# Start of the main loop of a two-layer graph kernel: a row sum moved to step 1, two residuals reordered

### What does this kernel compute?

```python
h = relu(layernorm(x))                                   # h0
x = x + (adj @ (h @ W + b)) / adj.sum(-1, keepdims=True)  # layer 0
h = relu(layernorm(x))                                   # h1
q, k, v = h @ Wq.T + bq, h @ Wk.T + bk, h @ Wv.T + bv
w = adj * exp(q @ k.T)
x = x + (w / w.sum(2, keepdims=True)) @ v                # layer 1
```

### What does the change do?

Four edits. ScalarE's row sum of batch 1, tile 0, which stood ahead of the last h0 of the prologue and the first exponential, goes to the end of step 1, and the load that reuses its buffer moves with it in the queue of SyncE. VectorE's residual of h0 tile 3 of batch 1 goes from ahead of the first product to behind it and two transposes. GpSimd's residual of adjacency tile 19 goes from behind the first weights' residual to ahead of it.

```diff
-SUMS_FIRST = {1: [], 2: [(1, 1)]}
+SUMS_FIRST = {1: [(1, 0)], 2: [(1, 1)]}
...
             load_rows(6)
-            load_nat(1, 2)
...
                     if t in (7, 15) and b + 1 < B:
                         rstd_x1(b + 1, 1 if t == 7 else 3)
+                    if b == 0 and t == 0:
+                        adj_lo(19)
                     w = weight_buf(b, t)
                     pool.wait_ge(p_hi_ready, nth(TILES, b, t))
                     pool.tensor_tensor(lo[:, w], pf[:, t % 2], hi[:, w],
                                        ALU.subtract).then_inc(p_lo_ready, 1)
                     if t in (4, 10) and b + 2 < B:
                         rstd_x(b + 2, 0 if t == 4 else 1)
-                    if b == 0 and t == 0:
-                        adj_lo(19)
...
             h0_relu(1, 3)
-            row_sums(1, 0)
             h0_relu(1, 4)
...
             layer0_end(0, 3)
-            h0_split(1, 3)
...
                     if b == 0 and t == 0:
+                        h0_split(1, 3)
                         h0_split(1, 4)
```

### What does the profiler show before the change?

How to read it: one execution, slowest core, us unless ns; L and a number is a source line. 1 busy time by engine, 2 the same in 40 slices (tenths; PEclk the granted TensorE clock), 3 DMA queues, 4 the chain that set the end, 5 groups by cost and what they waited for, 6 DMA issues and landing times.

```text
span 715.5 us, 12497 instructions
## 1 busy us (share of the span) xinstructions
PE 699.8 (98%) x4230; PEld 621.5 (87%) x4230; DVE 454.1 (63%) x1132; ACT 475.4 (66%) x864; POOL 461.9 (65%) x429
## 2 busy tenths in 40 slices
PE   5998999999999999999999999999999999999997
PEld 5886988989988898888988888898888989888897
DVE  6997666756766666665766756676666754735432
ACT  5678767676766667676676676767776676745443
POOL 5968676676666766576676666766677575653443
PEclk9999999999999999999999999999999999999999
DMA  9996655066542466344662555425755145300101
GB/s 227 251 214 149 175 126 142 31 148 148 148 118 58 120 148 179 87 102 116 155 159 60 118 146 146 127 56 124 188 131 140 38 116 121 85 5 1 30 24 36
DMA packets 99711, 83.93 MB, mean 117 GB/s; under 512 B 8768, under 2 KB 91968, under 8 KB 99648
## 3 DMA queue, kind: packets, MB, share of 16 engines
q1 hardware_dynamic: 98464, 82.35, 47.1%
q10 hardware_dynamic: 1184, 0.79, 0.4%
HBM read 74.71 MB, written 8.39 MB: 116 GB/s over the span
## 4 chain that ended last, share of the span: by engine, by line
PE 89%; ACT 1%; DVE 1%; issue 1%; POOL 0%; DVEq 0%; ACTq 0%
PE att L937 8%; PE att L935 8%; PE att L936 8%; PE agg L935 8%; PE agg L937 8%; PE agg L936 8%; PE bank_s L935 7%; PE bank_s L937 7%; PE bank_s L936 7%; PE bank_t L935 6%; PE bank_t L937 6%; PE bank_t L936 6%; PE bank_t L1113 2%; ACT h L535 0%; DVE xs L739 0%
## 5 line engine op out<-in xcount | busy, mean ns | idle before, releaser
L467 POOL TENSOR_TENSOR lo<-pf,hi 128x512 fp32r<-128x512 f32 x128 | 166.1, 1297 | 186.8 <-ACT hi L640 186.6
L401 POOL TENSOR_TENSOR lo<-a_t,hi 128x512 fp32r<-128x512 f32 x124 | 160.5, 1296 | 6.0 <-ACT hi L508 4.9
L907 DVE TENSOR_TENSOR pf<-bank_s,a_t 128x512 f32<-128x512 f32 x118 | 81.3, 689 | 103.9 <-ACT bank_s L627 103.3
L937 PE MATMUL att<-v_hi,lo 128*128 128x258 f32 x512 | 144.4, 282 | 0.0
L935 PE MATMUL att<-v_hi,hi 128*128 128x258 f32 x512 | 144.2, 282 | 0.0
L936 PE MATMUL att<-v_lo,hi 128*128 128x256 f32 x512 | 144.1, 281 | 0.0
L627 ACT ACTIVATE bank_s<-bank_s,gk 128x512 f32<-128x512 f32 x118 | 77.9, 660 | 87.8 <-PE bank_s L937 86.6
L640 ACT ACTIVATE hi<-pf 128x512 fp32r<-128x512 f32 x128 | 80.8, 631 | 65.2 <-DVE pf L907 61.5
L936 PEld LDWEIGHTS att<-v_lo,hi 128*128 128x128 f32 x512 | 96.5, 189 | 4.3
L935 PEld LDWEIGHTS att<-v_hi,hi 128*128 128x128 f32 x512 | 96.3, 188 | 4.3
L937 PEld LDWEIGHTS att<-v_hi,lo 128*128 128x128 f32 x512 | 96.7, 189 | 0.0
(11 more groups left out here) (181 smaller groups left out, 1456.5 us busy)
## 6 DMA issues: line engine op xcount, KB each, us to landing
rows<-in_adj_dram SPq DMA_DIRECT2D x124, 256.0 KB, 4.7
nat<-in_adj_dram SPq DMA_DIRECT2D x240, 128.0 KB, 2.7
xs<-in_x_dram SPq DMA_DIRECT2D x60, 128.0 KB, 4.0
out_dram<-xs SPq DMA_DIRECT2D x60, 128.0 KB, 2.4
rows<-in_adj_dram SPq DMA_DIRECT2D x6, 128.0 KB, 3.7
xs<-in_x_dram SPq DMA_DIRECT2D x4, 64.0 KB, 2.7
xs<-in_x_dram ACTq DMA_DIRECT2D x4, 64.0 KB, 2.9
rows<-in_adj_dram ACTq DMA_DIRECT2D x2, 128.0 KB, 3.5
```

The source lines that it names most:

```text
L401: pool.tensor_tensor(lo[:, adj_buf(n)], a_t[:, n % RING], hi[:, adj_buf(n)], ALU.subtract).then_inc(a_lo_ready, 1)
L467: pool.tensor_tensor(lo[:, w], pf[:, t % 2], hi[:, w], ALU.subtract).then_inc(p_lo_ready, 1)
L907: dve.tensor_tensor(pf[:, t % 2], score_bank(b, t), a_t[:, (TILES * b + t) % RING], ALU.mult).then_inc(p_ready, 1)
L937: return pe.matmul(dst, l_lo, r_hi, start=False, stop=stop)
```

### How long did it take before?

| | before |
|---|---|
| median of 3 runs | 717.6 us (717.48 to 717.82) |
| the profiled execution: time, span | 717.26 us, 715.5 us |
| PE, DVE, ACT, POOL busy | 98%, 63%, 66%, 65% |
| PE busy in 60 to 70 us | 8.72 of 10 us |
| PE busy in 70 to 80, 80 to 90, 90 to 100 us | 10.00 of 10 us each |
| a row sum (ACT, L502), mean | 1045 ns |
| a weights' residual (POOL, L467), mean | 1297 ns |

### Faster or slower?

About level: a run takes 0.16% less time than it did.

| | before | after |
|---|---|---|
| median of 21 runs each | 717.57 us | 716.38 us |
| ratio, 95% interval | | 0.9984 (0.9978 to 0.9990) |
| the profiled execution: span | 715.5 us | 714.5 us |
| PE busy in 60 to 70 us | 8.72 of 10 us | 9.36 of 10 us |
| PE busy in 70 to 80, 80 to 90, 90 to 100 us | 10.00 each | 10.00 each |

The kernel is 1.2 us faster by the medians, 0.16%; by the interval, 0.7 to 1.6 us.

What follows compares the result with a forecast made beforehand. TensorE, busy 98% of the span, was taken to bound the kernel. A gain of 0.94 us in all, less some 0.15 us for the row sum, made 0.8 us, or 716.8 us, range 716.2 to 717.6.

Steps and rivals of the forecast that it cites:

- TensorE's three gaps: Near the change: 1.46 us ahead of the second scores, 0.61 ahead of a transpose, 0.61 ahead of tile 19's aggregation.
- the rival of the prediction: Steps 1 to 3: ScalarE 1.2 us, GpSimd 0.3 us further behind, TensorE waits repeatedly; about 719.2 us; chance of slower 0.06.
- The row sum gives nothing: Ahead of the first exponential: moving it gains nothing by itself, since VectorE, still in its statistics, is later.
- The h0 residual gives 0.33 us: VectorE's 0.41 us residual ahead of the first product: without it product, second scores, h1 and transpose come 0.33 us earlier.
- Tile 19's residual gives 0.61 us: GpSimd's residual put first ends near 62.3, so the aggregation follows the transpose, closing its 0.61 us gap.
- The row sum in step 1 costs 0.15 us: Row sum now ahead of the second transpose's copy, which the next z product needs: some 0.15 us taken back.
- the values start right behind the aggregation: After tile 19's aggregation: the first weights' residual ends near 63.7, ahead of its use near 64.1.

### Why was the prediction right, and where its sum was off?

The main cause: TensorE, which is busy 98% of the time, lost less between the aggregation of tile 18 and the scores of step 2, because GpSimd made tile 19's residual (the low part of its float32 values) before the first weights' residual, and VectorE made the first weight product before an h0 residual. That stretch, from the start of tile 18's last matmul to the start of these scores, took 8.62 us before and 7.57 us after. With tile 19's residual moved alone it took 7.82 us (0.80 us less) and the kernel 716.73 us; with the h0 residual moved alone, 8.31 us (0.31 us less) and 717.18 us; with the row sum and its load moved alone, 8.65 us and 717.64 us, against 717.52 us for the kernel before. With both residuals moved and the row sum left, the stretch took 7.55 us and the kernel 716.32 us.

- **What bounds it.** The prediction said that only what shortens TensorE's three gaps there (ahead of the second scores, of a transpose and of tile 19's aggregation) moves the end. That held: the stretch lost 1.05 us, and the time 1.19 us by the medians (0.7 to 1.6 us by the interval of the ratio). From 70 to 100 us TensorE stayed busy 10.00 of every 10 us, so the rival of the prediction, by which ScalarE and GpSimd fall behind in steps 1 to 3 and TensorE waits there repeatedly, fell. Its time of 719.2 us did not follow from its own terms either: the gain lost and over 2 us more make over 719.6 us.
- **The row sum gives nothing.** It held. After the change the exponential ended at 58.67 us, 0.16 us behind the start of tile 18's last matmul instead of 0.45 us, and the product still did not start before VectorE was through its statistics, at 59.30. The time that ScalarE won became a wait of 0.62 us for an h0 buffer.
- **The h0 residual gives 0.33 us.** It held: the gap ahead of the second scores fell from 1.46 to 1.13 us, and the stretch by 0.31 us with this part alone.
- **Tile 19's residual gives 0.61 us.** The mechanism held, and the term was too small: it measured 0.80 us. The 0.61 us was the recorded idle time, counted from the recorded end of the transpose. Without the wait TensorE started the aggregation 0.19 us before that end (62.77 against 62.96 us in the kernel after). The aggregation started 1.27 us after the transpose's start before and 0.47 us after, and that difference is the gain.
- **The row sum in step 1 costs 0.15 us.** This term missed. The z product that was to wait (the next product of the transposed h1, in step 2) lies behind the stretch; it started 10.44 us after tile 18's last matmul with the whole change and 10.40 us with the row sum left where it was, and 0.02 us of that lies in the stretch already. ScalarE's copy behind the row sum came late, yet VectorE's residual of it ended at 68.73 us, 0.22 us ahead of the z product, which started in TensorE's own rhythm at 68.95 us. The residual was no later than without the row sum: there an h0 residual ahead of it in VectorE's queue took 1.61 us, and 0.56 us with the row sum in step 1, so that in both kernels the residual ended 3.01 us after the start of the second transpose (65.72 and 65.39 us).
- **A small loss that was not forecast.** The prediction had the values start right behind the aggregation. With both residuals moved, the weights' residual took 1.48 us instead of 1.28 us and ended at 64.07 us, 0.15 us ahead of the values' first matmul; the load of that matmul's weights came at 64.18 us, 0.04 us ahead of it. The values took 1.50 us (64.22 to 65.72) where they took 1.44 us before and 1.43 us with tile 19's residual moved alone (there the load came 0.24 us ahead): 0.06 us.

The terms as measured are 0.33 and 0.80 us, less 0.06 us for the values: 1.07 us, against 1.05 us in the stretch. The forecast of 0.8 us had 0.94 less 0.15 us. It put the time at 716.8 us, 0.42 us above the measured 716.38 us. Two terms make 0.34 us of that: tile 19's was 0.19 us too small, and the 0.15 us for the row sum was taken off for nothing. The 0.06 us of the values goes the other way, and the rest lies outside the stretch.

The copy, VectorE's work behind it and the z product after the change, which show that the row sum cost nothing there:

```profile
67.37 0.57 ACT L546 ACTIVATE ht_hi<-bank_t 128x512 fp32r<-128x512 f32 x1
...
67.56 0.56 DVE L667 TENSOR_TENSOR h_lo<-hf,h_hi 128x256 fp32r<-128x256 f32 x1 [2.22 <-ACT h_hi L493]
...
68.05 0.68 DVE L763 TENSOR_TENSOR ht_lo<-bank_t,ht_hi 128x512 fp32r<-128x512 f32 x1
...
68.72 0.40 PE L935 MATMUL agg<-hi,h_lo 128*128 128x512 f32 x1
68.95 0.40 PE L933 MATMUL bank_t<-ht_hi,m_hi 128*128 128x512 f32 x1
```

The matmuls ahead of the z product start 0.23 us apart, and so does the z product: it waited for nothing. VectorE's two rows with both residuals moved and the row sum left where it was:

```profile
66.19 1.61 DVE L669 TENSOR_TENSOR h_lo<-hf,h_hi 128x256 fp32r<-128x256 f32 x1 [1.18 <-ACT h_hi L494]
67.72 0.68 DVE L765 TENSOR_TENSOR ht_lo<-bank_t,ht_hi 128x512 fp32r<-128x512 f32 x1
```

What stays open is the rest of the difference of the medians, 0.14 us beyond the stretch. The interval of the ratio is about 0.9 us wide and holds it, and no run was made for it. In the profiled executions of the kernels before and after, the part ahead of the stretch was 0.30 us longer after the change and the part behind it 0.25 us shorter; over the six kernels profiled, the part behind it took from 648.4 to 648.7 us.

### What carries over to other kernels?

When two operations stand in one queue, put first the one whose consumer comes first on the engine that bounds the kernel: the order of two GpSimd operations was worth 0.80 us of TensorE here, and the second still came in time. An operation ahead of a wait costs something only if its engine is the last to arrive; the row sum stood in ScalarE's queue ahead of the exponential, and VectorE was later. Price a gap of a pipelined engine from start to start of the operations around it, and compare over a stretch between two of its own instructions when the gain is near what the start of an execution varies by.

### What did the runs show of the hardware?

The same subtraction on VectorE took three times as long or more where a GpSimd subtraction was under way. The timelines of VectorE and GpSimd before the change:

```profile
60.74 1.28 POOL L467 TENSOR_TENSOR lo<-pf,hi 128x512 fp32r<-128x512 f32 x1 [0.50 <-ACT hi L640]
...
61.14 1.17 DVE L669 TENSOR_TENSOR h_lo<-hf,h_hi 128x256 fp32r<-128x256 f32 x1
```

and with tile 19's residual moved alone, where GpSimd is still waiting when VectorE begins:

```profile
61.41 0.38 DVE L669 TENSOR_TENSOR h_lo<-hf,h_hi 128x256 fp32r<-128x256 f32 x1
61.63 1.29 POOL L401 TENSOR_TENSOR lo<-a_t,hi 128x512 fp32r<-128x512 f32 x1 [1.13 <-ACT hi L508]
```

Begun 0.40 us into GpSimd's operation, VectorE's ended 0.29 us behind that one's end, after 1.17 us; begun 0.22 us ahead of it, it took 0.38 us. With the h0 residual moved alone, two of them took 2.59 us together. The Trainium skill, "SBUF — State Buffer", "Who interferes with whom", says that a VectorE instruction with two SBUF inputs contends with a GpSimd instruction that reads SBUF; the trace agrees, with 1.17 against 0.38 us.

GpSimd lost time as well. With the whole change two h0 residuals stand one behind the other on VectorE, and the second is still under way when GpSimd begins the weights' residual:

```profile
61.11 1.79 DVE L667 TENSOR_TENSOR h_lo<-hf,h_hi 128x256 fp32r<-128x256 f32 x2
...
62.59 1.48 POOL L468 TENSOR_TENSOR lo<-pf,hi 128x512 fp32r<-128x512 f32 x1
```

The first of the two took 0.38 us, the second 1.49 us, to 62.90 us, and the weights' residual 1.48 us. With tile 19's residual moved alone only one h0 residual stands there; it ended at 61.79 us, and the weights' residual, begun at 62.88 us, took 1.30 us. That kernel and the one with both residuals moved, where it took 1.48 us too, differ only in the place of the h0 residual. So the 0.06 us that the values lost in the account above came with the second h0 residual beside the weights' residual.
